# The ternary feed-forward stage as one pipeline over batches, with its convolution on TensorE

**Profile.** The page is one execution under the profiler, slowest core; times in us unless marked ns, Lnnn a source line. Parts: engine busy times, 40 slices in busy tenths (PEclk is TensorE's granted clock), DMA queues, the critical chain, the costliest instruction groups (busy, mean ns, idle before and its releaser), DMA issues. The chain is left out here.

```text
span 7032.0 us, 87824 instructions
## 1 busy us (share of the span) xinstructions
PE 5842.4 (83%) x28490; PEld 3574.0 (51%) x28490; DVE 3456.0 (49%) x7185; ACT 2729.3 (39%) x5532; POOL 571.0 (8%) x904
## 2 busy tenths in 40 slices
PE   5999999489969999969999599994999934467766
PEld 3556555356635555535555467773566612244433
DVE  3434544222243453536666322223555577768887
ACT  3444544122234454425666200000455411167750
POOL 2000000101110000001111000000000000024430
PEclk9999999699979999969999699997999955588875
DMA  1000000029710000000000100000000000000000
GB/s 39 1 0 0 0 0 1 19 92 313 279 48 1 0 0 0 0 34 1 0 0 0 34 7 0 0 0 31 1 0 0 0 12 0 0 7 0 0 2 24
DMA packets 91385, 166.05 MB, mean 24 GB/s; under 512 B 30003, under 2 KB 58612, under 8 KB 91124
## 3 DMA queue, kind: packets, MB, share of 16 engines
q1 hardware_dynamic: 84084, 147.53, 6.2%
q0 software_dynamic: 7168, 16.80, 0.9%
HBM read 143.29 MB, written 21.02 MB: 23 GB/s over the span
## 5 line engine op out<-in xcount | busy, mean ns | idle before, releaser
L2693 DVE TENSOR_REDUCE a_negmax<-a_S 128x2 f32<-128x1024 f32 (+3 forms) x512 | 420.9, 822 | 845.8 <-PE a_S L2622 844.1
L2677 ACT ACTIVATE a_prob<-a_S,a_negmax 128x512 f32<-128x512 f32 (+3 forms) x1024 | 531.4, 527 | 134.5 <-DVE a_negmax L2693 132.9
L2620 PE MATMUL a_S<-a_kT,a_qT 72*128 72x512 f32 (+7 forms) x2048 | 544.3, 468 | 41.4 <-ACT a_prob L2677 31.5
L1818 PE MATMUL f1s_D<-f1s_down,f1s_hT 128*128 128x256 f32 x2304 | 501.5, 380 | 15.0 <-DVE f1s_hT L1746 15.0
L1818 PEld LDWEIGHTS f1s_D<-f1s_down,f1s_hT 128*128 128x128 f32 x2304 | 436.4, 190 | 86.8 <-issue 28.1
L949 POOL TENSOR_TENSOR a_weights<-a_weights,triT 128x128 f32<-128x128 f32 x512 | 258.5, 534 | 2542.6 <-DVE a_weights L1116 2542.6
L1006 DVE TENSOR_REDUCE a1f_negmax<-a1f_V 128x1 f32<-128x512 f32 x512 | 329.6, 686 | 229.0 <-PE a1f_V L1391 226.7
L2685 ACT ACTIVATE a_probT<-a_T 128x512 f32<-128x512 f32 x384 | 229.6, 598 | 486.3 <-PE a_T L2653 481.5
L1414 PE MATMUL a_A<-a_q_stacked,a_k_stacked 128*128 128x512 f32 (+3 forms) x1024 | 371.8, 408 | 25.3 <-ACT a_weights L1266 25.1
L2653 PE MATMUL a_T<-ident,a_prob 128*128 128x128 f32 x2560 | 349.9, 276 | 6.2 <-DVE a_prob L2711 5.6
L2620 PEld LDWEIGHTS a_S<-a_kT,a_qT 72*128 72x128 f32 (+1 forms) x2048 | 244.1, 188 | 203.4 <-ACT a_prob L2677 100.0
(11 more groups left out here) (471 smaller groups left out, 11006.6 us busy)
## 6 DMA issues: line engine op xcount, KB each, us to landing
moe_wg<-in_L_ffn_routed_gate_w SPq DMA_DIRECT2D x64, 512.0 KB, 5.8
moe_wu<-in_L_ffn_routed_up_w SPq DMA_DIRECT2D x64, 512.0 KB, 6.6
moe_wd<-in_L_ffn_routed_down_w SPq DMA_DIRECT2D x64, 512.0 KB, 5.8
moe_y_rows<-moe_y SPq DMA_DIRECT2D x64, 128.0 KB, 5.4
moe_x_rows<-f0s_xs SPq DMA_DIRECT2D x8, 512.0 KB, 2.9
f_saved<-h SPq DMA_DIRECT2D x1, 4096.0 KB, 13.3
f1s_down<-in_L_ffn_W_experts SPq DMA_DIRECT2D x8, 512.0 KB
r_old<-f_saved SPq DMA_DIRECT2D x8, 512.0 KB, 8.2
```

The costliest lines, as they stand in the source:

```text
L1818: last = nc.tensor.matmul(Dn[n_dn % 2][:, r * D:(r + 1) * D], hT[:, j, (q + r) * P:(q + r + 1) * P], down[i][e][:, j, :], start=j == 0, st ...
L2620: nc.tensor.matmul(s[:, e, 0:n], lhs(e, q), rhs(e)[:, 0:n], start=True, stop=False)
L2677: last = nc.scalar.activation(self.prob[:, j % 2, e, self.at[q]:self.at[q] + n], self.bank(b, (j, q))[:, e, 0:n], ACT.Exp, bias=self.negma ...
L2693: self.nc.vector.tensor_reduce(self.negmax[:, j % 2, q, :], self.bank(b, (j, q))[:, :, 0:(q + 1) * P], AX, ALU.max, negate=True).then_inc( ...
```

**Timings so far.**

- median of 3 runs: 7034.66 us (7031.77 to 7042.94)
- the profiled execution, own time: 7033.76 us
- its span in the profile: 7032.0 us
- busy, whole span: TensorE, VectorE, ScalarE, GpSimd: 5842.4, 3456.0, 2729.3, 571.0 us
- granted TensorE clock, whole span: 0.896 of full speed
- ternary stage in the trace: 5632.9 us (first weight DMA) to 6152.4 us (last moments)
- one batch of it: 61.4 us

**Task.**

```python
def act_quant(x):
    scale = 127.0 / jnp.clip(jnp.max(jnp.abs(x), axis=-1, keepdims=True), 1e-05)
    return jnp.clip(jnp.round(x * scale), -128, 127) / scale
def weight_quant(w):
    scale = 1.0 / jnp.clip(jnp.mean(jnp.abs(w)), 1e-05)
    return jnp.clip(jnp.round(w * scale), -1, 1) / scale
def bit_linear(x, w):      # forward value: act_quant(x) times weight_quant(w)
    ...
h = bit_linear(x, w1)
h = depthwise_conv1d(h.transpose(0, 2, 1), conv_w, conv_b)   # 3 taps along the tokens, one filter per hidden unit
h = h.transpose(0, 2, 1)
h = jax.nn.silu(h)
return bit_linear(h, w2)
```

**Modification.** The stage becomes one pipeline over batches: in one iteration each engine works on batch b and finishes steps of batches b-1 and b-2. The first two iterations stand outside the loop. The convolution moves to TensorE, as float32 matmuls of `hs`, shifted by the tap, with diagonal matrices `taps` that ScalarE makes once. Even groups get all three taps there; odd groups get two, and VectorE adds the third while it reads the PSUM bank. ScalarE also makes the diagonals of the scales, and after silu the absolute values; VectorE keeps a running maximum over the groups, and TensorE transposes that alone. The multiplication of the hidden values by their scale moves to GpSimd (half of it in the last batch). The rounding of the second weight matrix moves into the first iteration.

```diff
+        hs, taps = sb("hs", [P, NH, T + 2]), sb("taps", [P, NH, 3, P])
+        s, sq, peak = sb("s", [P, NH, T]), sb("sq", [P, NH, T], BF16), sb("peak", [P, T])
+        size = sb("size", [P, NH, T])
+        mixed = sb("mixed", [P, NH // 2, T])
+        XT, SP_ = ps("XT", BF16, KC * T), ps("SP")
+        H1, C, O = ([ps(f"{n}{i}") for i in range(2)] for n in "HCO")
+        BEHIND = 3
+        EARLY = 3
...
+        @block.gpsimd
+        def _(pool):
+            G = nc.gpsimd
+            def scale_hidden(b, j):
+                pool.wait_ge(spread_ready, hidden_spread(b) + 1)
+                G.tensor_tensor(s[:, j, :], s[:, j, :], spread[:, 1, :], ALU.mult).then_inc(scaled, 1)
+            with pool.Fori(0, B - 1) as b:
+                for j in range(NH):
+                    scale_hidden(b, j)
+            for j in range(NH // 2):
+                scale_hidden(B - 1, j)
...
         @block.vector
...
+            def token_scales(b, done):
+                lc = Links(done)
+                dve.wait_ge(tr_full, b + 1)
+                lc.link(V.tensor_reduce(amax[:, 1, :], SP_[:, :].rearrange("p (q n) -> p q n", q=QT), AX, ALU.max,
+                                        apply_absolute_value=True))
+                scales(lc.link, 1)
+                lc.link(V.tensor_scalar(up[:, 1, :], up[:, 1, :], QMAX, None, ALU.mult))
+                dve.sem_inc(scales_ready, 1)
...
+            def raise_peak(b, j):
+                dve.wait_ge(size_ready, b * NH + j + 1)
+                if j == 0:
+                    if not is_first(b):
+                        dve.wait_ge(tr_full, b)
+                    V.tensor_copy(peak[:, :], size[:, j, :]).then_inc(peak_step, 1)
+                    return
+                dve.wait_ge(peak_step, b * NH + j)
+                V.tensor_tensor(peak[:, :], peak[:, :], size[:, j, :], ALU.max).then_inc(peak_step, 1)
+
+            def last_tap(b, j):
+                n = b * NH + j
+                dve.wait_ge(c_full, n + 1)
+                if not is_first(b):
+                    dve.wait_ge(s_ready, n - NH + 1)
+                V.scalar_tensor_tensor(mixed[:, j // 2, :], hs[:, j, 2:T + 2], cw[:, j, 2:3], C[1][:, :], ALU.mult, ALU.add
+                                       ).then_inc(mix_ready, 1)
...
+            def to_hidden(b, j):
+                n = b * NH + j
+                dve.wait_ge(h1_full, n + 1)
+                V.tensor_tensor(hs[:, j, 1:T + 1], H1[j % 2][:, :], spread[:, 0, :], ALU.mult).then_inc(h1_free, 1)
+
+            def quantise_hidden(b, j):
+                if j == 0 and not is_first(b):
+                    dve.wait_ge(o_full, b * 2)
+                dve.wait_ge(scaled, b * NH + j + 1)
+                V.tensor_scalar(sq[:, j, :], s[:, j, :], ROUND, ROUND, ALU.add, ALU.subtract).then_inc(sq_ready, 1)
...
+            def iteration(b):
+                done = 0 if is_first(b) else FRONT + 1 + (b - 1) * PER
+                inputs(b, done)
+                if is_first(b):
+                    ternary(1, w2f, w2q)
+                else:
+                    for j in range(EARLY, NH):
+                        raise_peak(b - 1, j)
+                        if j == EARLY:
+                            last_tap(b - 1, NH - 1)
+                    token_scales(b - 1, done + FRONT + 1)
+                dve.wait_ge(spread_ready, input_spread(b) + 1)
                 for j in range(NH):
...
-                    V.tensor_scalar(cv, hs[:, j, 1:T + 1], cw[:, j, 1:2], None, ALU.mult).then_inc(S["conv_step"], 1)
...
-                    V.scalar_tensor_tensor(cv, hs[:, j, 0:T], cw[:, j, 0:1], cv, ALU.mult, ALU.add
-                                           ).then_inc(S["conv_step"], 1)
...
-                    V.scalar_tensor_tensor(cv, hs[:, j, 2:T + 2], cw[:, j, 2:3], cv, ALU.mult, ALU.add
-                                           ).then_inc(S["conv_ready"], 1)
-                for q in range(QT):
-                    for i in range(2):
-                        n = 2 * q + i
-                        dve.wait_ge(S["tr_full"], b * 2 * QT + n + 1)
-                        V.tensor_reduce(part[:, q, i:i + 1], TR[n % 2][:, :], AX, ALU.max, apply_absolute_value=True
-                                        ).then_inc(S["tr_free"], 1)
...
-                    link(V.tensor_tensor(s[:, j, :], s[:, j, :], spread[:, 1, :], ALU.mult))
...
+                    to_hidden(b, j)
+                    if not is_first(b) and j > 0:
+                        quantise_hidden(b - 1, j - 1)
+                    if not is_early(b, 2):
+                        if j in (2, 4):
+                            residual(b - 2, j // 2 - 1)
+                        if j in (3, 5):
+                            moments(b - 2, j // 2 - 1)
+                    if j - BEHIND - 1 > 0 and (j - BEHIND - 1) % 2 == 1:
+                        last_tap(b, j - BEHIND - 1)
+                    if j >= NH - EARLY:
+                        raise_peak(b, j - NH + EARLY)
+                if not is_first(b):
+                    quantise_hidden(b - 1, NH - 1)
+                    output_scales().then_inc(step, 1)
+
+            iteration(0)
+            iteration(1)
+            with dve.Fori(2, B) as b:
+                iteration(b)
...
         @block.scalar
...
+            def diagonals(i, row, n):
+                act.wait_ge(scales_ready, n)
+                for q in range(QT):
+                    last = X(diag[:, i, q, :], c.ident[:, :], ACT.Copy, scale=row[:, q:q + 1])
+                last.then_inc(diag_ready, 1)
+            def spread_out(i, n):
+                act.wait_ge(sp_full, n)
+                X(spread[:, i, :], SP_[:, :], ACT.Copy).then_inc(spread_ready, 1)
...
+            def silu(b, j):
...
+                X(s[:, j, :], source, ACT.Silu, bias=cb[:, j:j + 1]).then_inc(s_ready, 1)
+            def sizes(b, j):
...
+                X(size[:, j, :], s[:, j, :], ACT.Abs).then_inc(size_ready, 1)
...
+            for j in range(NH):
+                for k in range(3):
+                    last = X(taps[:, j, k, :], c.ident[:, :], ACT.Copy, scale=cw[:, j, k:k + 1])
+                last.then_inc(taps_ready, 1)
+            def iteration(b):
+                inputs(b)
+                if not is_first(b):
+                    token_scales(b - 1)
                 for j in range(NH):
...
+                    silu(b, j)
+                    if j > 0:
+                        sizes(b, j - 1)
+                    if j == NH - 2 and not is_last(b):
+                        input_diagonals(b + 1)
+                sizes(b, NH - 1)
...
         @block.tensor
...
+            def token_peaks(b):
+                pe.wait_ge(peak_step, (b + 1) * NH)
+                pe.wait_ge(spread_ready, hidden_spread(b))
+                for q in range(QT):
+                    last = nc.tensor.transpose(SP_[:, q * P:(q + 1) * P], peak[:, q * P:(q + 1) * P], c.ident[:, :])
+                last.then_inc(tr_full, 1)
...
+            def iteration(b):
+                pe.wait_ge(xq_ready, b + 2)
...
+                last.then_inc(xt_full, 1)
+                spread_scales(0, input_spread(b))
+                if not is_early(b, 2):
+                    outputs(b - 2, 1)
+                if not is_first(b):
+                    token_peaks(b - 1)
+                pe.wait_ge(xt_free, b + 1)
                 for j in range(NH):
+                    if j == 2 and not is_first(b):
+                        spread_scales(1, hidden_spread(b - 1))
+                    pe.wait_ge(h1_free, b * NH + j + 1)
                     for k in range(KC):
                         last = M(H1[j % 2][:, :], w1q[:, k, j * P:(j + 1) * P], xqT[:, k, :], start=k == 0, stop=k == KC - 1)
...
+                    if j >= BEHIND:
+                        convolve(b, j - BEHIND)
+                for j in range(NH - BEHIND, NH):
+                    convolve(b, j)
+                if not is_first(b):
+                    outputs(b - 1, 0)
+
+            def convolve(b, j):
...
+                terms = (1, 0, 2) if j % 2 == 0 else (1, 0)
+                for i, k in enumerate(terms):
+                    last = M(C[j % 2][:, :], taps[:, j, k, :], hs[:, j, k:k + T], start=i == 0, stop=i == len(terms) - 1)
+                last.then_inc(c_full, 1)
...
+            outputs(B - 2, 1)
+            token_peaks(B - 1)
+            spread_scales(1, hidden_spread(B - 1))
+            for i in range(QT // 2):
+                outputs(B - 1, i)
```

More of the change, by code:

```diff
@@ L2250, in ternary_ffn @@
-        S = {n: sem(n) for n in names}
-        block = st.enter_context(nc.Block())
+        XT, SP_ = ps("XT", BF16, KC * T), ps("SP")
+        H1, C, O = ([ps(f"{n}{i}") for i in range(2)] for n in "HCO")
+        (loaded, setup, sums_ready, sums_full, cw_ready, taps_ready, step, scales_ready, xq_ready, xt_full, xt_free, diag_ready,
+         sp_full, spread_ready, h1_full, h1_free, c_full, mix_ready, s_ready, size_ready, peak_step, tr_full, scaled, scaled_here, sq_ready, o_full, o_free) = (
```

(292 more changed lines are left out.)

30 lines of the change are left out of this document (2 added, 28 removed).

**Forecast.** VectorE bounds the stage by serial order, not throughput. Seven batches of 37 us, a first of 27, setup 25 and tail 34 make 345 us in place of 519, so the kernel falls about 175 us to 6860 us, range 6810 to 6935.

**Outcome.** Run time went down by 2.3%.

The kernel takes 6874.61 us (median of 3 runs, 6864.85 to 6878.47) against 7034.66 us; the ratio is 0.9767, with a 95% interval of 0.9745 to 0.9789. The profiled execution took 6878.47 us, with a span of 6876.6 us.

The account below looks back on a forecast made before the run.

Parts of the forecast that it names:

- A serial order, not throughput, bounds the stage before: Ternary stage before the change: VectorE busy 45.8 us of a batch's 61.4, the other 15.6 waiting for TensorE and ScalarE.
- VectorE falls to about 27 us of work per batch, TensorE rises to 28 at full clock or 33 at 0.85: Ternary stage, per batch: VectorE loses 18.4 us of taps and scalings; TensorE gains 20 float32 matmuls, 18 us.
- A circuit of 37 us per batch: Ternary stage's loop over engines: VectorE ahead of the scales about 15 us, trip to GpSimd 5, eight products up to 17.
- GpSimd's products take work off VectorE: Hidden scaling in the ternary stage: eight scalings of 0.686 us leave VectorE per batch; GpSimd's products take 17 us at most.
- The stage takes 345 us in place of 519: Ternary stage: seven batches of 37 us, a first of 27, a setup of 25 and a tail of 34.
- The rest of the kernel does not change: Outside the ternary stage: no change in time, so the kernel falls by about 175 us, all from the stage.
- The way to a slower kernel: Ternary stage: convolution doubled to 36 us, sixteen table loads of 1.28 us, 66 us per batch, 7065 us; slower 0.03.

**Why the prediction was right in its sum, and where a term was not.**

The main cause of the measured outcome is that batches now overlap: the pipeline over batches brings 11.9 of the 21.6 us per batch without the convolution's move, and the other 9.7 us, from that move, come only inside it. Moving the convolution to TensorE alone, with batches still serial, left the kernel where it was (7045.8 against 7040.5 us, 61.5 us per batch). The pipeline with every other move but with the convolution on VectorE brought the batch from 61.4 to 49.5 us and the kernel to 6944.1 us; with the convolution on TensorE as well it is 39.8 us and 6874.6 us.

How the 11.9 us of the pipeline divide among the running maximum, the diagonals on ScalarE, the products on GpSimd and the overlap itself was not tried. What speaks for the overlap is that VectorE's work hardly fell (45.8 to 44.8 us per batch) while its idle time fell from 15.6 to 4.7 us. Of that idle time 3.2 us per batch (25.2 us in the stage) stood ahead of the reductions that the running maximum replaces:

```profile
L2331 DVE TENSOR_REDUCE t_part<-t_TR 128x1 f32<-128x512 f32 x64 | 42.7, 689 | 25.2 <-PE t_TR L2402 24.9
```

The table loads that fell away are no rival. They ended in ScalarE's idle time: after the two loads of one batch before the change, ScalarE stood idle for 24.2 and 2.2 us.

- *A serial order, not throughput, bounds the stage before.* Right. With the convolution on TensorE and batches serial, VectorE was busy only 33.2 of 61.2 us and the batch was not shorter.
- *VectorE falls to about 27 us of work per batch, TensorE rises to 28 at full clock or 33 at 0.85.* TensorE's part was right: 31.2 us at a granted clock of 0.91. VectorE's 28.4 us are near by some luck. The terms that the prediction names come to less than its 27: 45.8 less 18.4, less 1.8 for the diagonals (14.0 us in the stage before), is 25.6. The roundings, slower beside GpSimd, put 3.3 us back (8 x 0.41), and for that the prediction had no term.
- *A circuit of 37 us per batch: 15 ahead of the scales, 5 to the first GpSimd product, then up to 17 of products.* The sum came near (39.2 us in one batch followed through the trace), but by luck in its last term. VectorE's part ahead of the scales took 16.0 us, and the trip 3.3 us to the start of the first GpSimd product, 4.6 us to the first rounding behind it. GpSimd's products took 10.6 us, not up to 17, and did not set the pace: they were done some 9 us before the next iteration began. In their place, behind those 16.0 and 4.6 us, stood 18.6 us of VectorE's own queue, 15.8 of them busy. Two things lengthened it. VectorE's rounding took 0.84 us in the mean where it took 0.43 before, because of GpSimd: with the multiplication of the hidden values by their scale back on VectorE it was 0.43 again. And the third taps of the odd groups, 0.74 us each, stood in VectorE's queue behind other work: TensorE waited 3.3 us for one of them and ScalarE 9.1 us. With these taps on TensorE too the batch fell from 39.8 to 34.0 us and the kernel to 6842.6 us, although TensorE had 20% more convolution to do. Of those 5.8 us, 3.0 are the taps' work; that the rest is their place in the queue is read from the waits and was not tried by itself, and TensorE's granted clock, which rose from 0.91 to 0.95 in the same step, may have a part in it.
- *GpSimd's products take work off VectorE.* True of the products and of almost no use to the time: with them back on VectorE the stage took 6.7 us more, and the kernel 6876.8 us, the same within its interval.
- *The stage takes 345 us in place of 519.* It took 350.1 us. The setup measured 19.6 us (25 forecast), the first batch 25.2 (27), the seven others 273.6 to the end of VectorE's last iteration (259), the tail 31.7 (34). The batches alone missed by 14.6 us; that the other three terms were 9.5 us shorter than forecast, and made up most of it, is luck.
- *The rest of the kernel does not change.* In the two profiled executions it was 14 us longer after, in unchanged code. The stage saved 169.4 us where 174 were forecast, 4.6 us less; together that is the distance between 6860 and the 6878.5 us of the profiled execution. The median execution, at 6874.6 us, lies 14.6 us above the forecast.
- *The way to a slower kernel: a TensorE clock near half, and a table load for every Abs.* Neither came. The granted clock was 0.91, and ScalarE loaded a table once in the stage, in place of 16 times before.

On the slow rounding, the Trainium skill's page "SBUF — State Buffer", section "Who interferes with whom", says that VectorE in a two-port mode, or with two inputs from SBUF against a GpSimd instruction that reads SBUF, competes with GpSimd for one pair of ports, and that whoever comes first holds it for the whole instruction, while a VectorE instruction with one SBUF input outside those modes is not touched. The trace agrees: the rounding took 0.41 to 1.48 us, the products with two SBUF inputs that VectorE makes in the last batch 0.68 to 1.78 us, and the scaling of the first product, with one input in PSUM, 0.67 to 0.69 us throughout. That the rounding runs in a two-port mode is not shown by the trace.

**What to carry to other kernels.**

In a loop that handles one batch after another, ask first whether an engine's idle time is an order or a lack of throughput: in the serial order here, 12.6 us per batch moved off the busiest engine all came back as waiting. Overlap the batches first; then moving work can count. Look then at the place of each small instruction in an in-order queue. One that empties a bank for another engine may be better off without a third engine between: taking the third tap off VectorE gave 5.8 us per batch. Issuing it earlier was not tried. An elementwise product given to GpSimd beside VectorE work in SBUF should be priced with what it does to VectorE's instructions (here 3.3 us per batch of slower rounding against 5.5 us of products), not only with the time that leaves VectorE.

**What the runs showed of the hardware.**

- A GpSimd product of two 128x512 float32 tiles took 1.32 us (8 in 10.56 us), 2.5 times the 0.534 us of the 128x128 form for four times the elements. It varied: over the whole stage the mean was 1.37 us, and 1.56 us with the convolution on VectorE beside it.
- In a stretch with a granted clock of 1.00, the higher of its two levels (5798.4 to 5808.7 us), a record of the convolution on TensorE starts every 0.43 us while they follow each other, so a float32 matmul of 512 columns, two records, costs about 0.86 us.
- ScalarE alternated Silu, Abs and Copy for the whole stage with one table load of 1.28 us. The page "ScalarE: Activation LUTs" of the Trainium skill, section "Table sets: the hidden batching unit", says that cheap functions such as abs and copy are in every table set; the single load agrees. Yet the kernel before, with Silu and Copy alone, loaded a table 16 times, twice per turn of ScalarE's loop. The count followed the pipeline and not the convolution: with only the convolution moved there were 16 loads again, in the pipeline with the convolution on VectorE there was one. Which part of the pipeline's code does it was not tried.
